# First weights partly read in place, gathers and sums re-spread, and the last tile shared out anew

## The edit

The first 13 features of `w0` are read from `w0` itself; only the other 26 go through DRAM copies, which are smaller. The small loads are split evenly over two queues; VectorE prepares the first weights before the last look-up; the second part of `w1` is loaded without waiting for the gathers, and its low halves are computed in smaller pieces. GpSimd makes 15 instead of 18 gathers of the second group ahead of its first sum, and spreads the rest by a list. For quarters 1 to 4 the sum of x1 directly follows the low part. In the last tile ScalarE takes banks 1, 3 and 5; GpSimd sums its 12 partials while VectorE adds its two accumulators, and VectorE adds both.

```diff
+WRAP = F // 3
+LAST_ACT_BANKS = (1, 3, 5)
+LOW_AT = {0: range(0, 3), 2: (3, 4), 3: (5,), 4: (6,), 5: (7,), 6: (8, 9)}
+LAST_STEPS = ((0, 6, 6), (0, 3, 3), (0, 2, 1), (0, 1, 1))
-def act_banks(j):
+def act_banks(j, i=0):
+    if j == GROUPS - 1 and i == TILES - 1:
+        return LAST_ACT_BANKS
     return ACT_BANKS if j else FIRST_ACT_BANKS
-THIRD_LAST, THIRD_PER_TILE = 8, 2
+EARLY_TILES = TILES - GATHER_FROM
+SECOND, THIRD = (15, 15, 19, 22, 26, 29, 33, 36, 39), (12, 16, 19, 23, 26, 29, 33, 36, 39)
...
+        def add_last(eng):
+            s, done = parts[:, (TILES - 1) % 2], steps_before(GROUPS - 1, TILES - 1)
+            eng.wait_ge(act_part, features_before(True, GROUPS, 0))
+            for n, (to, of, count) in enumerate(LAST_STEPS):
+                if n:
+                    eng.wait_ge(add_step, done + n)
+                eng.tensor_tensor(s[:, to:to + count], s[:, to:to + count], s[:, of:of + count],
+                                  ALU.add).then_inc(add_step, 1)
...
-            load_small(sp, range(0, n_small, 3))
-            sp.dma_start(w0_cols[:, 0:F, :], src).then_inc(w0_in, 16)
-            sp.dma_start(w0_cols[:, F:F + ROT - 1, :], src[:, 0:ROT - 1, :]).then_inc(w0_in, 16)
...
+            load_small(sp, range(0, n_small, 2))
+            def rotated(flat, first, features, row, step, dst):
+                for r in range(RPC):
+                    n = len(range(r, ROT, RPC))
+                    rows = bass.AP(tensor=flat.tensor, offset=flat.offset + r * step * M,
+                                   ap=[[row * M, features], [RPC * step * M, n], [1, M]])
+                    sp.dma_start(dst[F * r + first:F * r + first + features, 0:n, :], rows).then_inc(v_in, 16)
+            src, n = w0.rearrange("(f g) m -> f g m", g=F), F - WRAP
+            sp.dma_start(w0_cols[:, 0:n, :], src[WRAP:F, WRAP:F, :]).then_inc(w0_in, 16)
+            sp.dma_start(w0_cols[:, n:n + ROT - 1, :], src[WRAP:F, 0:ROT - 1, :]).then_inc(w0_in, 16)
+            sp.dma_start(w0_rows[0:n, :, :], src[WRAP:F, WRAP:F, :]).then_inc(w0_in, 16)
+            sp.dma_start(w0_rows[n:2 * n, :, :], src[0:n, WRAP:F, :]).then_inc(w0_in, 16)
+            rotated(w0, 0, WRAP, F + 1, 1, va)
+            rotated(w0, 0, WRAP, F + 1, F, vb)
+            sp.wait_ge(w0_in, 16 * 4)
+            rotated(w0_cols.rearrange("f g m -> (f g) m"), WRAP, n, n + ROT, 1, va)
+            rotated(w0_rows.rearrange("f g m -> (f g) m"), WRAP, n, n + 1, n, vb)
             for k, banks in enumerate(W1_PARTS):
-                if k:
-                    x0_is_gathered(sp, 0)
...
+            x0_is_gathered(sp, 0)
             sp.wait_ge(zeroed, 3)
...
-                    if not by_vector(j, i):
+                    if by_vector(j, i):
+                        add_last(pool)
+                    else:
                         add_up(pool, j, i)
...
-            load_small(act, [i for i in range(n_small) if i % 3])
+            load_small(act, range(1, n_small, 2))
...
                 if due(j, s, X1L_AT):
-                    x1_low(due(j, s, X1L_AT)[0])
-                if due(j, s, S0_AT):
+                    n = due(j, s, X1L_AT)[0]
+                    x1_low(n)
+                    if is_whole(n):
+                        sum_x1(n)
+                if due(j, s, S0_AT) and not is_whole(due(j, s, S0_AT)[0]):
                     sum_x1(due(j, s, S0_AT)[0])
...
             for n in range(PICKS):
                 pick_rows(n)
-            dve.wait_ge(v_in, 16 * 2 * RPC)
...
+                if n == PICKS - 2:
+                    first_weights()
+            first_weights_low()
+            w1_low(LOW_AT[0])
...
-                if c == 2:
-                    w1_low(W1_PARTS[1][:2])
-            w1_low(W1_PARTS[1][2:])
+                if c > 0 and c in LOW_AT:
+                    w1_low(LOW_AT[c])
...
             dve.wait_ge(x2_ready, GROUPS * TILES - 1)
-            add_up(dve, GROUPS - 1, TILES - 1)
+            s, n = parts[:, (TILES - 1) % 2], features_of(True, GROUPS - 1, BANKS, TILES - 1)
+            dve.wait_ge(dve_part, features_before(False, GROUPS, 0))
+            dve.tensor_tensor(s[:, n, :], s[:, n, :], s[:, n + 1, :], ALU.add).then_inc(last_step, 1)
+            dve.wait_ge(add_step, steps_before(GROUPS - 1, TILES - 1) + len(LAST_STEPS))
+            dve.wait_ge(last_step, 1)
+            dve.tensor_tensor(x2[:, TILES - 1, :], s[:, 0, :], s[:, n, :], ALU.add).then_inc(x2_ready, 1)
```

More of the change, by code:

```diff
@@ L49, in bank_features, with features_of @@
     return range(FPB * u, min(F, FPB * u + FPB))
-def act_banks(j):
+def act_banks(j, i=0):
+    if j == GROUPS - 1 and i == TILES - 1:
+        return LAST_ACT_BANKS
     return ACT_BANKS if j else FIRST_ACT_BANKS
-def features_of(act, j, u=BANKS):
-    return sum(len(bank_features(k)) for k in range(u) if (k in act_banks(j)) == act)
+def features_of(act, j, u=BANKS, i=0):
+    return sum(len(bank_features(k)) for k in range(u) if (k in act_banks(j, i)) == act)
 def features_before(act, j, i, u=0):
-    return sum(TILES * features_of(act, g) for g in range(j)) + i * features_of(act, j) + features_of(act, j, u)
+    n = sum(TILES * features_of(act, g) for g in range(j)) + i * features_of(act, j) + features_of(act, j, u, i)
+    if j == GROUPS:
+        n += features_of(act, GROUPS - 1, BANKS, TILES - 1) - features_of(act, GROUPS - 1)
+    return n
 SUMS = max(features_of(True, j) for j in range(2)) + 2
@@ L79, in halvings @@
     return steps if left else steps[:-1], (left or [1])[0]
+LAST_STEPS = ((0, 6, 6), (0, 3, 3), (0, 2, 1), (0, 1, 1))
+assert features_of(True, GROUPS - 1, BANKS, TILES - 1) == 12
 def steps_before(j, i):
@@ L226, in build @@
         onehot_t = onehot_t[0:SMALL_ROWS]
-        w0_cols = nc.dram_tensor("w0_cols", (F, F + ROT - 1, M), FP32).ap()
-        w0_rows = nc.dram_tensor("w0_rows", ((F + ROT - 1) * F, M), FP32).ap()
+        w0_cols = nc.dram_tensor("w0_cols", (F - WRAP, F - WRAP + ROT - 1, M), FP32).ap()
+        w0_rows = nc.dram_tensor("w0_rows", (2 * (F - WRAP), F - WRAP, M), FP32).ap()
         x0_rows = nc.dram_tensor("x0_rows", (P, D, FX), FP32).ap()
@@ L288, in build @@
         add_step = sem("add_step")
+        last_step = sem("last_step")
         x2_ready = sem("x2_ready")
@@ L407, in _ @@
             sp.dma_start(ident[:], c_ident).then_inc(ident_in, 16)
-            load_small(sp, range(0, n_small, 3))
-            src = w0.rearrange("(f g) m -> f g m", g=F)
-            sp.dma_start(w0_cols[:, 0:F, :], src).then_inc(w0_in, 16)
-            sp.dma_start(w0_cols[:, F:F + ROT - 1, :], src[:, 0:ROT - 1, :]).then_inc(w0_in, 16)
[L414 to L418, removed]
+            load_small(sp, range(0, n_small, 2))
+            def rotated(flat, first, features, row, step, dst):
                 for r in range(RPC):
@@ L421, in _ @@
                     rows = bass.AP(tensor=flat.tensor, offset=flat.offset + r * step * M,
-                                   ap=[[row * M, F], [RPC * step * M, n], [1, M]])
-                    sp.dma_start(dst[F * r:F * (r + 1), 0:n, :], rows).then_inc(v_in, 16)
+                                   ap=[[row * M, features], [RPC * step * M, n], [1, M]])
[10 more added lines that the diff above has]
+            rotated(w0_rows.rearrange("f g m -> (f g) m"), WRAP, n, n + 1, n, vb)
             sp.dma_start(ids_all[:, 1:GROUPS, :], ids[P:B, :].rearrange("(j p) f -> p j f", p=P)).then_inc(ids_in, 16)
             for k, banks in enumerate(W1_PARTS):
-                if k:
-                    x0_is_gathered(sp, 0)
                 fs = slice(FPB * banks[0], min(F, FPB * (banks[-1] + 1)))
@@ L524, in spread @@
             def spread(g, n):
[L526 to L532, removed]
+                if g == 1 or g == 2:
+                    done = SECOND if g == 1 else THIRD
+                    return done[0] * n // EARLY_TILES if n <= EARLY_TILES else done[n - EARLY_TILES]
                 return min(F, -(-F * n // GATHER_TILES))
@@ L554, in _ @@
                 for i in range(TILES):
-                    if i < (THIRD_LAST if j == 1 else GATHER_LAST) and j + 1 < GROUPS:
+                    if i < (len(SECOND) - 1 if j < 2 else GATHER_LAST) and j + 1 < GROUPS:
                         n = i + TILES - GATHER_FROM
@@ L654, in layer1 @@
                 if pj >= 0:
-                    if pu in act_banks(pj):
+                    if pu in act_banks(pj, pi):
                         pe.wait_ge(act_part, features_before(True, pj, pi, pu + 1))
@@ L872, in _ @@
                     i, u = divmod(s, BANKS)
-                    if u in act_banks(j):
-                        if u == act_banks(j)[0]:
+                    if u in act_banks(j, i):
+                        if u == act_banks(j, i)[0]:
                             reach(act, x2_ready, j * TILES + i - 1)
@@ L877, in _ @@
                         for k, f in enumerate(bank_features(u)):
-                            act.activation(parts[:, i % 2, features_of(True, j, u) + k, :],
```

(26 more changed lines are left out.)

## The computation

```
e  = stack of 39 table rows per sample                 # (1024, 39, 16)
xk = e
for W in (f0, f1, f2):                                 # three cross layers, 128 maps each
    z   = einsum('bfd,bgd->bfgd', e, xk) as (b, f*g, d)
    cur = einsum('bpd,pm->bmd', z, W)
    outs += [cur];  xk = cur
z = sum over d of concatenate(outs)                    # (1024, 384)
h = relu(concatenate(z, dense_ctx) @ W_top1 + b_top1)
h = relu(h @ W_top2 + b_top2)
y = h @ W_top3
```

## Where the time went without the edit

| what | value |
|---|---|
| median of three runs | 1309.65 us (1309.47 to 1310.14) |
| profiled execution | 1309.23 us, span 1307.4 us |
| TensorE busy | 1261.9 us (97%) |
| VectorE busy | 1154.5 us (88%) |
| ScalarE busy | 783.5 us (60%) |
| GpSimd busy | 966.8 us (74%) |
| one gather on GpSimd (294 of them) | 963 ns, and 0.30 us to the next |
| from 140 to 160 us | TensorE busy 18.36 us, VectorE 18.82 us |
| layer 1 begins | 50.18 us |

### Profiler output for the unedited kernel

How to read it: one execution, slowest core, us unless ns; L and a number is a source line. 1 busy time by engine, 2 the same in 40 slices (tenths; PEclk the granted TensorE clock), 3 DMA queues, 4 the chain that set the end, 5 groups by cost and what they waited for, 6 DMA issues and landing times.

```text
span 1307.4 us, 22666 instructions
## 1 busy us (share of the span) xinstructions
PE 1261.9 (97%) x5999; PEld 1027.1 (79%) x5999; DVE 1154.5 (88%) x3681; ACT 783.5 (60%) x2415; POOL 966.8 (74%) x965
## 2 busy tenths in 40 slices
PE   3899999999999999999999999999999999999998
PEld 3666777788878888788887888878887888878886
DVE  6899999999899988899889998899989998899970
ACT  1445546675566755667556765667556675666543
POOL 7888678888788787877888787886888765555640
PEclk8899999999999999999999999999999999999999
DMA  6521325213121231203222132211312123120201
GB/s 189 141 60 38 77 71 137 53 26 91 50 61 38 57 81 43 58 25 85 55 58 53 25 89 54 61 45 36 90 41 60 37 61 75 39 57 22 35 1 17
DMA packets 105218, 78.28 MB, mean 60 GB/s; under 512 B 52358, under 2 KB 77904, under 8 KB 104980
## 3 DMA queue, kind: packets, MB, share of 16 engines
q1 hardware_dynamic: 94122, 73.52, 22.1%
q0 software_dynamic: 9408, 2.43, 2.1%
q10 hardware_dynamic: 1560, 0.90, 0.2%
HBM read 16.24 MB, written 4.94 MB: 16 GB/s over the span
## 4 chain that ended last, share of the span: by engine, by line
PE 90%; DVE 3%; POOL 2%; DMA 2%; issue 1%; ACT 1%; SPq 1%; POOLq 0%; DVEq 0%
PE u_ps L664 62%; PE x_ps L639 10%; PE post_ps L693 5%; PE post_ps L684 5%; PE post_ps L703 2%; PE x_ps L632 2%; DVE parts L1043 2%; PE post_ps L711 1%; PE post_ps L582 1%; POOL parts L394 1%; DMA w_rows<-L_rec_f 1%; POOL xg L516 1%; DMA p<-L_rec_f 1%; PE u_ps L684 1%; DVE x_rot L917 1%
## 5 line engine op out<-in xcount | busy, mean ns | idle before, releaser
L1043 DVE SCALAR_TENSOR_TENSOR parts<-u_ps,xp,parts 128x128 f32<-128x128 f32 x2864 | 793.6, 342 | 80.9 <-PE u_ps L664 73.7
L878 ACT ACTIVATE parts<-u_ps,xp 128x128 f32<-128x128 f32 x1872 | 537.9, 372 | 416.0 <-PE u_ps L664 403.7
L394 POOL TENSOR_TENSOR parts<-parts 128x1024 f32<-128x1024 f32 (+1 forms) x508 | 607.5, 1196 | 205.7 <-ACT parts L878 112.2
L664 PE MATMUL u_ps<-w_hi,x_hi 128*128 128x512 f32 (+1 forms) x1280 | 565.8, 442 | 2.2 <-DVE x_lo L927 1.1
L664 PE MATMUL u_ps<-w_hi,x_lo 128*128 128x512 f32 (+1 forms) x1280 | 497.0, 388 | 0.0
L664 PE MATMUL u_ps<-w_lo,x_hi 128*128 128x512 f32 (+1 forms) x1280 | 495.5, 387 | 0.0
L516 POOL DMA_INDIRECT xg<-tbl,ids_all x294 | 283.2, 963 | 84.1 <-issue 61.0
L664 PEld LDWEIGHTS u_ps<-w_hi,x_hi 128*128 128x128 f32 x1280 | 242.0, 189 | 59.5 <-DVE parts L1043 12.5
L664 PEld LDWEIGHTS u_ps<-w_hi,x_lo 128*128 128x128 f32 x1280 | 240.5, 188 | 49.5
L664 PEld LDWEIGHTS u_ps<-w_lo,x_hi 128*128 128x128 f32 x1280 | 242.6, 190 | 46.4 <-issue 6.7
L803 ACT ACTIVATE z_hi<-z_ps 117x512 fp32r<-117x512 f32 (+1 forms) x189 | 114.1, 604 | 40.8 <-DVE z_ps L917 39.3
(11 more groups left out here) (108 smaller groups left out, 669.7 us busy)
## 6 DMA issues: line engine op xcount, KB each, us to landing
x_rot<-xt SPq DMA_DIRECT2D x620, 78.0 KB
x2r<-x SPq DMA_DIRECT2D x256, 32.0 KB
xg<-tbl,ids_all POOLq DMA_INDIRECT x294
x_rows<-xp SPq DMA_DIRECT2D x8, 320.0 KB, 4.0
blk<-x_rows SPq DMA_DIRECT2D x128, 20.0 KB
wt_sb<-W_top SPq DMA_DIRECT2D x1, 768.0 KB
w_cols<-L_rec_f SPq DMA_DIRECT2D x1, 760.5 KB
w_rows<-L_rec_f SPq DMA_DIRECT2D x1, 760.5 KB
```

The lines of the kernel that those rows point to most:

```text
L394: eng.tensor_tensor(s[:, to:to + count], s[:, to:to + count], s[:, of:of + count], ALU.add).then_inc(add_step, 1)
L664: last = pe.matmul(out, x1[:, q % 2, r * P:(r + 1) * P], w[:, cols], start=(k == 0), stop=(k == 2))
L878: act.activation(parts[:, i % 2, features_of(True, j, u) + k, :], u_ps[s % RING][:, k * M:(k + 1) * M], ACT.Copy, scale=xp[:, j % 2, i, f: ...
L1043: dve.scalar_tensor_tensor(acc, prod, x0, acc, ALU.mult, ALU.add).then_inc(dve_part, 1)
```

## A guess before measuring

The prediction took TensorE to bound nearly the whole span; gains of 1.0 (start), 3.5 (first group) and 0.4 (end) sum to 4.9 us, giving 1304.8 us, range 1301.8 to 1307.8.

## Measured

Run time stayed within half a per cent, down by 0.31%.

The changed kernel took 1305.65 us (median of nine, 1304.0 to 1306.02) beside 1309.47 us for the kernel before, a ratio of 0.9969 with a 95% interval of 0.9959 to 0.9978: 3.8 us faster. The forecast was 1304.8.

The account below looks back on a forecast made before the run.

Parts of the forecast that it names:

- First group: First group: 15 early gathers instead of 18 and the earlier sum of x1 save 3.5 of TensorE's 4.9 us of waits.
- both cures: First group: fewer early gathers (first sums about three times 1.25 us earlier) and x1's sum two slots earlier share one idle time.
- Start: Before layer 1: less staging lets the second weights load earlier, so gathers bound; at most 1.3 us gained, 1.0 counted.
- The feared way to a slower kernel: Start: second part's load delays last gathers to about 37 us, layer 1 2.4 us later, nothing regained; 1312 us; slower 0.04.
- End: Last tile: VectorE's halvings become GpSimd's parallel job, final addition perhaps 1.3 us earlier; 0.4 us gain counted.

## Looking back

### Why the prediction came near, and which step failed

**The main cause of the gain is the earlier sum of x1 on VectorE, in the first group.** Alone in the kernel before, this reordering took the time from 1309.57 to 1307.01 us; it removes three waits of TensorE, 4.9 us in all, which come back in full when only the sum is put back in the changed kernel (1307.2 against 1305.65 us). In the old order VectorE worked through further products first and TensorE stood before the next quarter of the first layer.

**First group: forecast 3.5 of those 4.9 us, measured 3.1.** With both the later sum and the old spread of gathers put back, the changed kernel took 1308.72 us, so the two together give 3.1. The prediction said that both cures act on the same idle time, and so it was, unequally: in the changed kernel putting back the spread alone changed nothing (1305.49), while it costs 1.5 us when the sum is late as well (1308.72 against 1307.2). The prediction didn't divide the 3.5 between them. The reason that it gave for counting less than 4.9, VectorE's full load, was right: with the sum late TensorE waited 4.9 us for it and the time rose by 1.55, for with the sum early TensorE waits 2.7 us for VectorE's products, and with the sum late 0.2.

**Start: forecast 1.0 us gained; this is the step that failed.** It said that the second weights' load would come earlier, so that the gathered rows become the bound, and it took off only 0.3 us for loading the second part of these weights beside the last gathers. In the profiles layer 1 began 2.57 us later instead. Four of the measured kernels have this start (the changed one; with the later sum; with the old spread; with both), and their layer 1 began at 52.75, 51.99, 51.25 and 50.92 us, against 50.18 before: later in all, by 0.7 to 2.6. In time the start gave nothing that can be told: with both first-group changes put back the kernel took 1308.72 us beside 1309.17 for the kernel before (ratio 0.9992, interval 0.9983 to 1.0001). Two parts of the step were wrong.
- The load was not issued earlier. Three more of the small loads were moved to SyncE's queue, ahead of the staging, and the first staging copy was issued at 9.61 us instead of 4.90, the second weights' load at 23.96 instead of 23.14, although less was staged. In the four kernels with this start the splitting of the first part began at 31.13 to 32.54 us, before at 31.72. SyncE's queue in the kernel before, then in the changed one (start, length, line, operation):

```profile
1.66 3.20 SPq L360 DMA_DIRECT2D w_sb<-tbl  x6
4.90 1.29 SPq L412 DMA_DIRECT2D w_cols<-L_rec_f  x1
```

```profile
1.67 7.90 SPq L378 DMA_DIRECT2D w_sb<-tbl  x9
9.61 1.35 SPq L448 DMA_DIRECT2D w_cols<-L_rec_f  x1
```

- The gathered rows did become the bound, but at 36.66 us and not at 33.05. Their issue hardly changed (the last one left GpSimd at 31.26 us, before at 31.66); their arrival did, because both parts of the second weights were in flight at once. With only the second part waiting for the gathers again, the rows arrived at 32.39 us and the kernel took 1302.73 us. So this overlap, priced at 0.3, costs the changed kernel 2.9 us. In the profile of that run an earlier rise of TensorE's clock gave 1.5 us at the start and a fall took 1.7 at the end, so the two nearly cancel.

DMA traffic in the changed kernel from 30 us, in stretches of 1 or 2 us (busy us of TensorE, its weight load, VectorE, ScalarE, GpSimd; granted clock, DMA share, GB/s):

```profile
30.00:32.00 2.00, 0.00 (x0) 0.00 (x0) 1.44 (x8) 0.00 (x0) 0.96 (x2) 0.50 1.07 281
32.00:33.00 1.00, 0.00 (x0) 0.00 (x0) 0.00 (x0) 0.46 (x1) 0.00 (x0) 0.50 1.06 291
33.00:34.00 1.00, 0.00 (x0) 0.00 (x0) 0.80 (x2) 1.00 (x3) 0.00 (x0) 0.50 1.06 276
34.00:35.00 1.00, 0.00 (x0) 0.00 (x0) 1.00 (x2) 1.00 (x3) 0.00 (x0) 0.50 1.01 270
35.00:36.00 1.00, 0.00 (x0) 0.00 (x0) 0.10 (x1) 0.25 (x1) 0.00 (x0) 0.50 0.26 68
36.00:37.00 1.00, 0.00 (x0) 0.00 (x0) 0.00 (x0) 0.34 (x1) 0.31 (x1) 0.50 0.01 2
```

The DMA engines are full until 35 us; the last rows, asked for by 31.26, are there at 36.66, when the big load has drained. In the other three kernels with this start the traffic ends about half a microsecond sooner, and ScalarE finds the rows at 36.20 to 36.28. The Trainium skill (DMA: Bandwidth & Descriptors, Queues, rings and completion order) says that each DMA engine takes turns between the queues that have work, a packet at a time. By that alone one would expect the few gathered bytes to pass the load early. The trace does not show that, with 5.4 us from the last gather to the rows (4.3 to 5.4 in the four kernels), and the measurement decides; what held them is not shown.

**The feared way to a slower kernel was half right.** It said that the last gathers would slip to about 37 us and layer 1 start 2.4 us later. The profile has 36.66 and 2.57. It failed where it went on that nothing would come back later: from the first to the last matmul of layer 1 the changed kernel was 5.9 us shorter in the two profiles.

**End: forecast 0.4, measured 0.24 us in the traces.** The last addition of the last tile was expected about 1.3 us earlier and came 0.86 earlier: VectorE's final addition ends 3.33 us after the last matmul of layer 1 has ended (1269.54 - 1266.21) instead of 4.19 (1273.74 - 1269.55). The products that read the regrouped tiles still begin when the layer before lets them, and only their last wait for a transfer is gone. No run has the new end alone, so this figure rests on the two traces; VectorE's new order of preparing the weights at the start was not varied alone either.

In sum a gain of 4.9 us was forecast (1309.65 - 1304.8) and 3.8 came: 3.1 of 3.5 from the first group, 0.24 of 0.4 from the end, and from the start nothing clear of the scatter instead of 1.0. That the number came so near is in part luck. Between the two profiles the start was 3.6 us worse than forecast (2.57 lost, 1.0 gained by the forecast) and the stretch of layer 1 was 2.4 us better (5.9 instead of 3.5), and the two misses are tied: a later layer 1 finds GpSimd less late. The kernel with both first-group changes put back shows it. Its layer 1 began 0.7 us later than before (the clock rose sooner in that execution than in the changed kernel's), GpSimd's gathers for the second group 0.6 us earlier, VectorE waited 0.4 us for GpSimd instead of 2.2, and the stretch to the last matmul of layer 1 was one us shorter.

### What to carry to other kernels

A small reduction placed a few slots too late on a busy engine can stop another engine that reads its result in order: look for short waits that recur once per stage, and move the producer before the bulk work. Two cures of one idle stretch are not added, and their order matters, so try each alone and both put back. A wait in front of a bulk load may be there to keep a small, urgent transfer quick; before it goes, look at how long that transfer takes from issue to arrival with the queues full.

### What the runs showed of the hardware that was not expected

**The same matmuls at the start run at either level of the granted clock, from one profiled kernel to the next.** TensorE began its first transposes of x0 at 37.70 us in the changed kernel and at 37.25 with both first-group changes put back, two kernels that differ only in what comes after the start of layer 1; the granted clock stood at 0.50 until 43 us in the former and was 1.00 from 41 us in the latter. The chain of waits of the changed kernel:

```profile
42.05 1.71 PE x_ps L663 x2
43.76 0.58 PE post_ps L613 x4
...
44.77 0.86 PE x_ps L663 x2
```

and of the kernel with both put back:

```profile
41.20 0.86 PE x_ps L663 x2
42.06 0.44 PE post_ps L613 x4
```

The same pair of matmuls takes 1.71 us at the lower and 0.86 at the upper level. Layer 1 started 16.09 us after the permute in one and 14.72 in the other, and 15.76 and 14.97 in the two further kernels with this start, so a single profile of it is uncertain by more than a microsecond.

**The clock fell in the last stage of the two kernels whose second part of the load waits.** The windows of the kernel that took 1302.73 us (columns as for the DMA traffic above):

```profile
1268.00:1270.00 2.00, 0.98 (x6) 0.38 (x6) 0.00 (x0) 0.75 (x3) 0.00 (x0) 1.00 0.34 55
1270.00:1272.00 2.00, 1.76 (x4) 1.20 (x5) 0.00 (x0) 0.37 (x2) 0.00 (x0) 0.56 0.33 50
1272.00:1274.00 2.00, 2.00 (x6) 1.33 (x5) 0.00 (x0) 0.74 (x3) 0.00 (x0) 0.58 0.33 49
1274.00:1276.00 2.00, 2.00 (x9) 1.41 (x8) 0.00 (x0) 1.58 (x5) 0.00 (x0) 1.00 0.34 52
```

TensorE had been idle for parts of the stretch before, in the steps of the last layers of the group before, but so it had in the changed kernel (busy 0.84 us from 1272 to 1274), whose clock stayed at 1.00. In the kernel that also has the old spread the clock was 0.50 from 1274 to 1276 us. From the last matmul of layer 1 to the last copy the two executions took 37.85 and 37.86 us, against 36.19 in the changed kernel: 1.7 us that the repaired start gave back. Why the clock fell there, and whether it does so in every execution of these kernels, is not shown.

**GpSimd's copies took longer while VectorE worked beside them.** One copy of x0 on GpSimd, minimum, median and maximum in ns, in the kernel before and in the changed one:

```profile
L374 POOL COPY xp<-xg x3: 967/1157/4706, 33.0 to 38.6; 128x468 f32<-128x468 f32 x3
```

```profile
L392 POOL COPY xp<-xg x3: 961/965/1157, 36.7 to 38.5; 128x468 f32<-128x468 f32 x3
```

The slow one, the first, ran from 33.05 to 37.76 us, beside VectorE's five subtractions for the low halves of the weights (3.09 us from 32.90), which read two tensors from SBUF, and on for 1.8 us behind their end; in the changed kernel VectorE was idle at 36.69. The kernel before with the earlier sum alone has the same order and a first copy of 4966 ns. The Trainium skill (SBUF — State Buffer, Who interferes with whom) says that such a VectorE instruction and a GpSimd one that reads SBUF contend. The 4706 ns agree in kind. With the load waiting again, three such subtractions lay partly beside the copies: they took 2.68 us, against 1.90 in the changed kernel where GpSimd was idle, and the slowest copy took 1441 ns. So each slowed beside the other, but the size of it isn't settled.
